# A graph-attention layer with a mixture of experts: the normalised rows and the weights' low halves go to GpSimd, x is loaded earlier

## The chip, the core and the metric

The kernel runs on one core of a Trainium2 chip. Its engines work side by side and meet through semaphores: TensorE (PE, matrix products), VectorE (DVE), ScalarE (ACT, with a table of functions that it must load), GpSimd (POOL, which here also issues the DMAs that convert types) and SyncE (SP, which here only issues DMAs). The metric is the device time of one execution in microseconds, lower is better. Before the change the median of three runs was 448.58 us (448.28 to 449.25).

## The reference, cut to what matters

```
x, adj : (4096,128) f32, (4096,4096) int32
def gnn(z):                                   # z = layernorm(x)
    h  = in2 @ W.T + b
    f1 = h @ w1 + b1;  f2 = h @ w2 + b2
    logits = f1[:, None] + f2[None, :]
    coefs = softmax(leaky_relu(logits, 0.01) + NEG_BIG * (adj == 0), axis=-1)
    return coefs @ z
def ffn(z):                                   # 8 experts, hidden 256
    p = softmax(z @ gate_w + gate_b);  cw = p kept at its two largest, else 0
    return sum over e of cw[:, e] * (gelu(z @ W1[e] + b1[e]) @ W2[e] + b2[e])
x = x + gnn(layernorm(x))
out = x + ffn(layernorm(x))
```

## The kernel before, in words

The 4096 rows of the output are handled in eight blocks of 512 rows, s = 0 to 7. A leaky ReLU inside an exponential splits into a maximum of two products, so a coefficient tile (128 columns of the graph by 512 rows of a block) is one DVE operation: the larger of a row word and a column scalar, times the mask (`c`, line 1152). There are 32 such tiles k = 0 to 31 for each block, in a ring of five. For each, TensorE multiplies the normalised rows with it in three f16 products (lines 1425 to 1427: high times high, high times low, low times high), as every f32 number is held as a high and a low f16 half.

**The masks.** `load_adj(s, par)` on POOL's queue (lines 481 to 486, issue line 485) loads a block of the adjacency in four transfers and makes bytes of the int32 on the way; blocks 0 and 1 come in eight finer parts (line 496, 32 transfers). DVE transposes each block in four `turn`s (line 869), the turns of block s+1 standing between the coefficients of block s; the first of them, after k = 4, waits for the whole transfer. There is room for two blocks, so `load_adj` waits for the turns of the block two before.

**Ahead of the first coefficient.** SP loads `in2`, POOL loads x by chunks of 32 rows (`x_j`). TensorE transposes `in2` (line 1309), makes the score columns f1, f2 (64 small products, line 1315), transposes b1 (line 1326) and makes the first five score rows (line 1332). ACT copies the transposed `in2` out into `x2`, which stands free till then, takes the square root for the first layernorm (line 641), and makes the first 16 normalised tiles `xin` (`normed`, line 646), the other 16 behind the first row words. DVE makes the statistics (lines 874 and 882), the maxima over all scores (lines 893 to 898), with an all-reduce over partitions on POOL in between (line 499), and the biases (lines 901 to 910); then ACT makes r and u (lines 652, 653), DVE the first values `yf` with u and their halves (lines 914 to 932). `xin` is needed for the mean row only: TensorE sums it into bank 3 (`row_sum`, line 1340: four sums ahead of the blocks, four after k = 4 to 7 of block 0), and DVE makes it into `all_rows` in block 1 (lines 1200 to 1203).

**POOL's queue after that** is one program order: the gate's halves (`split`, line 503), `load_adj(2)`, constants (lines 517 to 531), the low halves of the values (line 535) and of the row words (line 540), `load_adj(3)`, then for s = 4 to 7 `add_own(s-4)` (line 570, adds x to the attention rows), `low_rows(s-4)` (line 576) and `load_adj(s)`, and in block 2 the row filler `fill`, which SP stores three times (line 419). Then come the scatters of the routed rows (line 546).

**SP's queue**: x for the residual (`x2`, line 404) after the last score row, then the expert weights into `share3` (lines 409 to 411) after block 0 and `adj_in[0]`.

**Behind each block** (in the next one, s): ACT copies the sums out (lines 680, 682), DVE takes 1/sum after k = 6, ACT scales the attention rows (line 692), POOL adds x (line 570), DVE takes the statistics after k = 12 (line 961) and nmr after k = 18 (line 971), ACT normalises (line 711), POOL makes the low halves. In block 2 ACT also makes the high halves of the weights (lines 779 to 782) and DVE their low halves, eight operations of 512 columns behind k = 16 to 23 (line 1179) and one for b2 (line 1185). From 298 us on the experts run; the diff does not touch that.

Of the kernel before, what the change touches and what calls it, by code (L numbers as in the profile page):

```python
# [30 lines left out]
def gnn_moe_kernel(nc, x, adj, in2, gnn_w, gnn_b, gnn_w1, gnn_b1, gnn_w2, gnn_b2,  # L31
# [46 lines left out]
    AIDED = 5  # L78
    ITEMS = [("dense", j) for j in range(FIRST)] + [("tile", t) for t in range(NT)] + [("dense", j) for j in range(FIRST, ND)]
# [3 lines left out]
    with ExitStack() as ctx:  # L83
# [18 lines left out]
        w1h = sb("w1h", [P, E, H], F16)  # L102
        w1l = sb("w1l", [P, E, H], F16)
        w2hl = sb("w2hl", [P, E * FC, 2, D], F16)
# [20 lines left out]
        W_sb = sb("W_sb", [P, D])  # L125
# [23 lines left out]
        nmrs = sb("nmrs", [P, NK])  # L149
        st1 = sb("st1", [P, NK, 6])  # L150
        mv1 = sb("mv1", [P, NK, 2])
        sd1 = sb("sd1", [P, NK])
        rs1 = sb("rs1", [P, NK])
        all_rows = sb("all_rows", [P, D])
        oT = sb("oT", [P, ST])
        empty = sb("empty", [P, ST], F16)
# [16 lines left out]
        b1_sb = sb("b1_sb", [E * FC, P])  # L173
        b1T = sb("b1T", [P, E * FC])
        b2hl = sb("b2hl", [2, E * D], F16)
# [4 lines left out]
        before32 = sb("before32", [P, P])  # L180
# [30 lines left out]
        gr = share1[:, :]  # L211
        lg = gr[:, 0:256].rearrange("p (n e) -> p n e", e=E)
# [23 lines left out]
        past2 = gr[0:1, 3400:3400 + NT * E].rearrange("p (t e) -> p t e", e=E)  # L236
        tile_e2 = gr[0:1, 3700:3700 + NT]
# [5 lines left out]
        b2_raw = gr[0:1, 3072:3072 + E * D]  # L243
# [3 lines left out]
        in2T = x2[:, :, :].rearrange("p k d -> p (k d)")  # L247
# [7 lines left out]
        xn_in = sem("xn_in")  # L255
# [29 lines left out]
        nmrs_ready = sem("nmrs_ready")  # L285
# [12 lines left out]
        w_step = sem("w_step")  # L298
        wsplit = sem("wsplit")
# [89 lines left out]

        block = ctx.enter_context(nc.Block())  # L390
# [3 lines left out]
        def _(sp):  # L394
            half = NK // 2
            sp.dma_start(W_sb[:], gnn_w).then_inc(small_in, 16)
# [6 lines left out]
            sp.wait_ge(f1row_ready, NB)  # L403
            sp.dma_start(x2[:], x.rearrange("(n p) d -> p n d", p=P)).then_inc(xn_in, 16)
# [50 lines left out]
        def _(pool):  # L455
# [43 lines left out]
            pool.partition_all_reduce(all_max[:], part_max[:], P, RMAX).then_inc(amax_ready, 1)  # L499

# [14 lines left out]
            load_adj(2, 0)  # L515

            pool.memset(before32[:], 1.0).then_inc(pool_step, 1)
# [5 lines left out]
            pool.affine_select(out=before32[:], in_=before32[:], compare_op=ALU.is_ge, fill=0.0, base=-1,  # L523
# [6 lines left out]
            pool.tensor_copy(before16[:], before32[:])  # L530
            pool.tensor_copy(tile_no[:], tile_i[:]).then_inc(ranks_const, 1)

            for q in range(1, NK // 4):
                pool.wait_ge(yh_made, q + 1)
                pool.tensor_tensor(y_lo[:, 4 * q:4 * q + 4], yf[:, 4 * q:4 * q + 4], y_hi[:, 4 * q:4 * q + 4],
                                   ALU.subtract).then_inc(yl_made, 1)
            for b in range(1, NB):
                pool.wait_ge(ghi_made, b + 1)
                part = slice(ST * b, ST * b + ST)
                pool.tensor_tensor(g_lo[:, part], g_raw[b % 2], g_hi[:, part], ALU.subtract).then_inc(glo_made, 1)  # L540

            load_adj(3, 1)

# [20 lines left out]
            def add_own(s):  # L564

                part = slice(s * TS, s * TS + TS)
                pool.wait_ge(att_ready, s + 1)
                if s == 0:
                    pool.wait_ge(xn_in, 16)
                pool.tensor_tensor(x2[:, part], x2[:, part], xs[:], ALU.add).then_inc(xs_ready, 1)  # L570

            def low_rows(s):

                part = slice(s * TS, s * TS + TS)
                pool.wait_ge(xtok_ready, s + 1)
                pool.tensor_tensor(rows16[:, part, D:2 * D], xn2[:], rows16[:, part, 0:D], ALU.subtract).then_inc(xld_ready, 1)  # L576

            for s in range(4, NS):
                add_own(s - 4)
                low_rows(s - 4)  # L580
                load_adj(s, s % 2)
                if s == 5:
                    pool.wait_ge(wsplit, 2)
                    pool.memset(fill, 0.0).then_inc(pool_step, 1)
                    pool.wait_ge(pool_step, 11)
                    pool.iota(fill[:, :, D].bitcast(I32), [[P, YR * TP]], base=2 * N, channel_multiplier=1).then_inc(fill_made, 1)
            add_own(AIDED - 1)
            low_rows(AIDED - 1)
# [31 lines left out]
        def _(act):  # L620
# [4 lines left out]
                     (b1_sb[:], b1.rearrange("e (c f) -> (e c) f", c=FC)),  # L625
# [17 lines left out]
            def normed(k0, k1):  # L643

# [942 lines left out]
```

## Time and profile before

| | |
|---|---|
| median of three runs | 448.58 us (448.28 to 449.25) |
| the profiled execution | 448.87 us, of it 447.0 us span |
| PE busy | 366.7 us (82%) |
| DVE busy | 356.4 us (80%) |
| ACT busy | 199.7 us (45%) |
| POOL busy | 205.1 us (46%) |
| chain that ended last | DVE 45%, PE 25%, DMA 11%, ACT 8%, POOL 5%, issue 4% |

The span runs from the first to the last instruction. A busy share is a mean over stages with different limits. The chain of waits is followed back from the last instruction, at each step to what released it. A bracket at the end of a row of the timeline says how long the engine had stood idle before it and what ended that.

### The profile page before, as it was taken

Reading aid. Unit: us, or ns where it says so; the run is one execution under the profiler, and the core shown is the slowest. Engines: PE = TensorE matmul, PEld = TensorE weight load, DVE = VectorE, ACT = ScalarE, POOL = GpSimd, SP = SyncE. Lnnn points to the kernel's source line nnn. Section 1 sums busy time; section 2 is a strip of 40 time slices with the busy share of each in tenths; the row PEclk is TensorE's granted clock in tenths of the full one; section 3 lists DMA queues with packets and bytes.
Section 4 is the critical chain, followed back from the end, with each engine's and each line's share of the span. In section 5 each row is a group of like instructions: output and inputs, shape, how many; then the busy total and the mean of one; then the engine's idle time right before and its main releaser. Section 6 shows DMA issues by size and latency. Waiting matters only on the chain.

```text
span 447.0 us, 7343 instructions
## 1 busy us (share of the span) xinstructions
PE 366.7 (82%) x2446; PEld 191.2 (43%) x2446; DVE 356.4 (80%) x836; ACT 199.7 (45%) x355; POOL 205.1 (46%) x250
## 2 busy tenths in 40 slices
PE   2699599879886888989789889797769799989980
PEld 2693133233422423424134234244456566665650
DVE  0345969599899999999999999977658677765784
ACT  0708797422612212223222131347777766657740
POOL 8930456511211413112117673178005777787791
PEclk9999899999999999999999999998989999999997
DMA  5999999599995699999941110011501233327255
GB/s 182 213 107 105 105 105 106 116 199 174 139 106 47 57 126 195 144 131 149 106 39 54 44 54 30 9 54 44 151 1 56 82 101 100 93 69 213 67 156 144
DMA packets 48598, 46.67 MB, mean 104 GB/s; under 512 B 4801, under 2 KB 44497, under 8 KB 48306
## 3 DMA queue, kind: packets, MB, share of 16 engines
q0 software_dynamic: 21440, 26.19, 46.9%
q1 hardware_dynamic: 26370, 19.99, 16.8%
q8 instruction: 21, 0.34, 0.3%
q10 hardware_dynamic: 752, 0.02, 0.1%
q14 instruction: 15, 0.12, 0.1%
HBM read 82.92 MB, written 13.59 MB: 216 GB/s over the span
## 4 chain that ended last, share of the span: by engine, by line
DVE 45%; PE 25%; DMA 11%; ACT 8%; POOL 5%; issue 4%; SPq 0%; ACTq 0%; DVEq 0%
DVE c L1152 27%; DMA mask<-in_adj 7%; DVE maskT L869 5%; PE bank L1315 3%; DMA share<-in_L_gnn_inlayer 3%; POOL choice_y L561 3%; PE bank L1425 2%; PE bank L1426 1%; PE bank L1427 1%; PE bank L1474 1%; ACT share L646 1%; ACT maskT L741 1%; DVE share L901 1%; DVE st L961 1%; DVE x L1241 1%
## 5 line engine op out<-in xcount | busy, mean ns | idle before, releaser
L1152 DVE SCALAR_TENSOR_TENSOR c<-bank,r_word,maskT 128x512 f32<-128x512 f32 x256 | 176.8, 736 | 10.4 <-issue 5.3
L1425 PE MATMUL bank<-c,Y 128*128 128x512 f16 x256 | 100.9, 394 | 39.1 <-DVE c L1152 37.2
L1426 PE MATMUL bank<-c,Y 128*128 128x512 f16 x256 | 99.7, 389 | 0.0
L1427 PE MATMUL bank<-c,Y 128*128 128x512 f16 x256 | 99.4, 388 | 0.0
L561 POOL DMA_INDIRECT choice_y<-Y,mask x62 | 69.4, 1119 | 44.4 <-DVE Y L1222 27.0
L1425 PEld LDWEIGHTS bank<-c,Y 128*128 128x128 f16 x256 | 24.6, 96 | 116.4 <-DVE c L1152 99.1
L546 POOL DMA_INDIRECT sorted_x<-rows,share x48 | 48.3, 1007 | 32.1 <-DVE share L1112 18.2
L869 DVE STREAM_TRANSPOSE maskT<-mask 128x1024 uint32<-128x1024 uint32 x32 | 39.3, 1231 | 1.5 <-DMA mask<-in_adj 1.5
L1427 PEld LDWEIGHTS bank<-c,Y 128*128 128x128 f16 x256 | 24.6, 96 | 33.8 <-issue 0.8
L1228 DVE SCALAR_TENSOR_TENSOR maskT<-mask,maskT 128x1024 f16<-128x1024 f32 x16 | 21.1, 1318 | 21.3 <-ACT maskT L741 21.3
L576 POOL TENSOR_TENSOR rows<-xn,rows 128x512 f16<-128x512 f32 x5 | 6.3, 1255 | 55.9 <-ACT rows L714 55.9
L1426 PEld LDWEIGHTS bank<-c,Y 128*128 128x128 f16 x256 | 24.9, 97 | 11.9 <-issue 4.2
L806 ACT ACTIVATE g_row<-bank,b1T 128x256 f32<-128x256 f32 x62 | 26.0, 471 | 6.0 <-PE bank L1490 5.8
L485 POOL DMA_DIRECT2D mask<-in_adj x24 | 15.7, 663 | 26.2 <-DVE maskT L869 26.2
L1211 DVE TENSOR_SCALAR g_row<-g_row 128x512 f16<-128x512 f32 x31 | 13.7, 441 | 17.5 <-ACT g_row L806 12.8
L799 ACT ACTIVATE mask<-bank 128x512 f16<-128x512 f16 x31 | 18.5, 598 | 17.6 <-PE bank L1474 15.8
L735 ACT ACTIVATE mask<-bank,b1T 128x512 f32<-128x512 f32 x32 | 21.0, 685 | 11.1 <-PE bank L1414 11.1
L1525 PE MATMUL bank<-w2hl,maskT 128*128 128x128 f16 x128 | 24.1, 229 | 0.0
L1526 PE MATMUL bank<-w2hl,maskT 128*128 128x128 f16 x128 | 23.9, 228 | 0.0
L1527 PE MATMUL bank<-w2hl,maskT 128*128 128x128 f16 x128 | 23.8, 227 | 0.0
L1506 PE MATMUL bank<-w2hl,g_row 128*128 x124 | 22.7, 222 | 0.0
L1508 PE MATMUL bank<-w2hl,g_row 128*128 x124 | 22.4, 219 | 0.0
(231 smaller groups left out, 734.0 us busy)
## 6 DMA issues: line engine op xcount, KB each, us to landing
mask<-in_adj POOLq DMA_DIRECT2D x24, 512.0 KB, 19.8
mask<-in_adj POOLq DMA_DIRECT2D x32, 128.0 KB, 25.4
mask<-sorted_x SPq DMA_DIRECT2D x31, 132.0 KB, 2.2
sorted_x<-share SPq DMA_DIRECT2D x2, 1584.0 KB, 38.2
maskT<-choice_y SPq DMA_DIRECT2D x10, 256.0 KB, 4.6
share<-in_L_gnn_inlayer SPq DMA_DIRECT2D x2, 1024.0 KB, 9.8
share<-in_x POOLq DMA_DIRECT2D x8, 256.0 KB, 11.9
out<-x SPq DMA_DIRECT2D x8, 256.0 KB, 2.7
```

The source lines that it names most:

```text
L546: pool.indirect_dma_start(out=sorted_x, out_offset=bass.IndirectOffsetOnAxis(ap=slot_i[:, v, n:n + 1].bitcast(U32), axis=0), in_=rows[:, n ...
L561: pool.indirect_dma_start(out=choice_y, out_offset=bass.IndirectOffsetOnAxis(ap=xt_id[:, t % XR, i, D:D + 1].bitcast(U32), axis=0), in_=y_ ...
L806: ins = act.activation(h[:, t % 2, f], bank[:, HB[(FIRST + t) % 2], TW * f:TW * f + TW], ACT.Gelu, bias=b1T[:, bass.ds(experts[t] * FC + f ...
L869: dve.transpose(at32v[:, par, PS_ * p:PS_ * p + PS_, :].rearrange("p s w -> p (s w)"), mask32[:, par * NP + p]).then_inc(turned, 1)
L1152: dve.scalar_tensor_tensor(c[:, (s * NK + k) % CR].rearrange("p (s i) -> p s i", i=32), bank[:, WORDS[par], :].rearrange("p (s i) -> p s i ...
L1425: mm(bank[:, par, :], y_hi[:, k], hi, start=(k == 0), stop=False)
L1426: mm(bank[:, par, :], y_hi[:, k], lo, start=False, stop=False)
L1427: mm(bank[:, par, :], y_lo[:, k], hi, start=False, stop=(k == NK - 1)).then_inc(c_used, 1)
L1506: mm(y, hh_, w2h, start=False, stop=False)
L1525: mm(y, hh_, wh, start=False, stop=False)
L1526: mm(y, hh_, wl, start=False, stop=False)
L1527: ins = mm(y, hl_, wh, start=False, stop=(t == TS - 1 and f == FC - 1))
```

## The change

- `normed` runs on POOL (`tensor_scalar`, subtract the mean, times 1/sd): 16 tiles ahead of the all-reduce, 16 behind it. ACT loads the Exp table instead. `nmrs` is gone.
- The b1 transpose stands ahead of the score columns. Of the four first turns DVE makes one before the scores, the others behind the biases, behind the first row words and behind the second values.
- The in-block row sums stand after k = 6, 11, 18 and 23.
- The transposed `in2` lies in the place of the weights (`wts`), so `x2` is free, and SP loads x in two parts once the eighth mask part has landed.
- POOL's order is new: low values, `load_adj(2)`, low values and words, gate split, `load_adj(3)`, constants, then by block s = 1 to 5 `load_adj(s+2)`, `add_own(s-1)`, `low_rows(s-1)`.
- The weights are split in block 3 (`SPLIT_IN`): ACT scales in place, then makes the high halves; POOL makes the low halves in two operations of 2048 columns and one for b2, then the filler.
- Several small tiles share memory with others (`oT`, `gr`).

```
+    SPLIT_IN = 3
...
+        wts = sb("wts", [P, N])
...
-        in2T = x2[:, :, :].rearrange("p k d -> p (k d)")
+        in2T = wts[:]
...
-            sp.wait_ge(f1row_ready, NB)
-            sp.dma_start(x2[:], x.rearrange("(n p) d -> p n d", p=P)).then_inc(xn_in, 16)
+            sp.wait_ge(adj_part[7], 64)
+            for v, part in enumerate((slice(0, 2 * TS), slice(2 * TS, NK))):
+                sp.dma_start(x2[:, part], x.rearrange("(n p) d -> p n d", p=P)[:, part]).then_inc(xn_in[v], 16)
...
+            def normed(k0, k1):
+                for k in range(k0, k1):
+                    ins = pool.tensor_scalar(xin[:, k], x_j[:, k], mv1[:, k, 0:1], rs1[:, k:k + 1], ALU.subtract, ALU.mult)
+                    if k % 4 == 3:
+                        ins.then_inc(xin_made, 1)
+            pool.wait_ge(rs1_ready, 1)
+            normed(0, NK // 2)
             pool.wait_ge(pmax_ready, 1)
             pool.partition_all_reduce(all_max[:], part_max[:], P, RMAX).then_inc(amax_ready, 1)
+            normed(NK // 2, NK)
...
+            low_values(1)
+            load_adj(2, 0)
+            for q in range(2, NK // 4):
+                low_values(q)
+                if q in (4, 6):
+                    low_words(q // 2 - 1)
+            for b in range(3, NB):
+                low_words(b)
...
+            load_adj(3, 1)
+            pool.wait_ge(S_ready, 1)
...
+            for s in range(1, AIDED + 1):
+                if s > 1:
+                    if s + 2 < NS:
+                        load_adj(s + 2, s % 2)
+                add_own(s - 1)
+                if s == SPLIT_IN:
+                    pool.wait_ge(whi_made, 1)
+                    pool.tensor_tensor(w1l, w1raw, w1h, ALU.subtract).then_inc(wsplit, 1)
+                    low_rows(s - 1)
+                    pool.wait_ge(whi_made, 2)
+                    pool.tensor_tensor(w2hl[:, :, 1, :], w2raw, w2hl[:, :, 0, :], ALU.subtract).then_inc(wsplit, 1)
...
+                    pool.tensor_tensor(b2_low, b2_raw, b2hl[0:1], ALU.subtract).then_inc(b2_lo, 1)
+                    pool.memset(fill, 0.0).then_inc(pool_step, 1)
...
+                else:
+                    low_rows(s - 1)
...
-            act.wait_ge(nmrs_ready, 1)
-            normed(0, NK // 2)
+            act.activation(warm[:], eps[:], ACT.Exp)
...
-            normed(NK // 2, NK)
...
-                    if p == 1 and s == 2:
+                    if p == 1 and s == SPLIT_IN:
                         act.wait_ge(w_in, 32)
-                        act.activation(w1h[:], w1raw, ACT.Copy, scale=W_SCALE).then_inc(whi_made, 1)
-                        act.activation(w2hl[:, :, 0, :], w2raw, ACT.Copy, scale=W_SCALE).then_inc(whi_made, 1)
+                        act.activation(w1raw, w1raw, ACT.Copy, scale=W_SCALE).then_inc(w_scaled, 1)
+                        act.activation(w2raw, w2raw, ACT.Copy, scale=W_SCALE).then_inc(w_scaled, 1)
                         act.wait_ge(b2_in, 16)
-                        act.activation(b2hl[0:1], b2_raw, ACT.Copy, scale=W_SCALE).then_inc(b2_hi, 1)
+                        act.activation(b2_raw, b2_raw, ACT.Copy, scale=W_SCALE).then_inc(w_scaled, 1)
+                        act.wait_ge(w_scaled, 1)
+                        act.activation(w1h, w1raw, ACT.Copy).then_inc(whi_made, 1)
+                        act.wait_ge(w_scaled, 2)
+                        act.activation(w2hl[:, :, 0, :], w2raw, ACT.Copy).then_inc(whi_made, 1)
+                        act.wait_ge(w_scaled, 3)
+                        act.activation(b2hl[0:1], b2_raw, ACT.Copy).then_inc(b2_hi, 1)
...
-                    if s == 2 and 16 <= k < 24:
-                        v, q = (k - 16) // 4, k % 4
...
-                        ins = dve.scalar_tensor_tensor(lo, raw, W_SCALE, hi, ALU.mult, ALU.subtract)
...
+            pe.wait_ge(late_in, 16 * 5)
+            pe.transpose(bank[:, 3, 0:E * FC], b1_sb, ident[0:E * FC, 0:E * FC]).then_inc(b1_ready, 1)
             pe.wait_ge(in2t_act, NB)
...
-                    if first and 4 <= k < 8:
-                        ins = row_sum(k)
-                        if k == 7:
+                    if first and k in (6, 11, 18, 23):
+                        ins = row_sum(4 + (6, 11, 18, 23).index(k))
+                        if k == 23:
```

## Rows read from the trace of the kernel before

**Rows 1.** Chain of waits in order of time: start us, us, what.
```profile
20.20 13.81 PE bank L1315 x64
36.73 6.28 ACT share L646 x16
43.03 1.28 ACT L652
```

**Rows 2.** Timeline of DVE, start to block 1: start us, us, engine, line, operation.
```profile
25.71 2.22 DVE L882 BATCH_NORM_AGGREGATE mv<-st 128x2 f32<-128x6 f32 x32
...
38.90 0.15 DVE L893 COPY f_col<-bank 128x32 f32<-128x32 f32 x1
...
41.39 0.15 DVE L910 TENSOR_SCALAR bias_u<-all_max 128x1 f32<-128x1 f32 x1
...
44.89 0.20 DVE L914 COPY rows<-u_col 128x32 f32<-128x32 f32 x1 [2.20 <-ACT u_col L653]
...
51.08 6.04 DVE L1152 SCALAR_TENSOR_TENSOR c<-bank,r_word,maskT 128x512 f32<-128x512 f32 x9
...
91.34 1.23 DVE L869 STREAM_TRANSPOSE maskT<-mask 128x1024 uint32<-128x1024 uint32 x1
```

**Rows 3.** Busy time by 2 us stretch; last three columns: PEclk, DMA share, GB/s.
```profile
80.00:82.00 2.00, 2.00 (x9) 0.71 (x8) 1.38 (x3) 1.38 (x2) 0.00 (x0) 1.00 0.61 62
82.00:84.00 2.00, 2.00 (x5) 0.56 (x4) 0.00 (x0) 0.08 (x1) 1.28 (x1) 1.00 0.00 0
...
86.00:88.00 2.00, 0.77 (x4) 0.32 (x5) 1.58 (x3) 1.51 (x3) 2.00 (x3) 1.00 0.98 288
```

**Rows 4.** Line 496, mask parts issued from 13.8 to 19.7 us.
```profile
L496 POOL DMA_DIRECT2D mask<-in_adj x12: 542/543/544, 13.8 to 19.7; - x12
...
DMA to landing us min/median/max: 20.7/24.7/28.7
```

**Rows 5.** DMA queues from 160 to 164 us: packets, MB, share of 16 engines.
```profile
q0 software_dynamic: 351, 0.34, 90.3%
q1 hardware_dynamic: 350, 0.18, 22.1%
```

**Rows 6.** Timeline of DVE, block 2 (from 115.6) and block 3 (from 150.50).
```profile
120.50 1.25 DVE L869 STREAM_TRANSPOSE maskT<-mask 128x1024 uint32<-128x1024 uint32 x1 [1.51 <-DMA mask<-in_adj]
...
150.50 3.38 DVE L1152 SCALAR_TENSOR_TENSOR c<-bank,r_word,maskT 128x512 f32<-128x512 f32 x5
153.80 1.23 DVE L869 STREAM_TRANSPOSE maskT<-mask 128x1024 uint32<-128x1024 uint32 x1
...
161.39 0.86 DVE L961 BATCH_NORM_STATS2 st<-x 128x6 f32<-128x128 f32 x4
...
166.86 0.15 DVE L971 SCALAR_TENSOR_TENSOR nmr<-mv,rs 128x4 f32<-128x4 f32 x1
...
178.07 3.38 DVE L1152 SCALAR_TENSOR_TENSOR c<-bank,r_word,maskT 128x512 f32<-128x512 f32 x5
```

**Rows 7.** Timeline of ACT, blocks 2 and 3.
```profile
117.71 1.91 ACT L779 ACTIVATE w1h<-share 128x2048 f16<-128x2048 f32 x1
...
121.31 1.04 ACT L782 ACTIVATE b2hl<-share 1x1024 f16<-1x1024 f32 x1
...
151.95 0.77 ACT L682 ACTIVATE empty<-bank,ident,steep_e 128x512 f16<-128x512 f32 x1
156.45 1.14 ACT L692 ACTIVATE xs<-bank,rinv 128x128 f32<-128x128 f32 x4 [3.73 <-DVE rinv L941]
```

**Rows 8.** Timeline of POOL, from block 2 to the scatters.
```profile
137.18 1.65 POOL L576 TENSOR_TENSOR rows<-xn,rows 128x512 f16<-128x512 f32 x1 [11.54 <-ACT rows L714]
...
157.67 1.28 POOL L570 TENSOR_TENSOR x<-x,xs 128x512 f32<-128x512 f32 x1 [4.17 <-ACT xs L692]
169.49 1.16 POOL L576 TENSOR_TENSOR rows<-xn,rows 128x512 f16<-128x512 f32 x1 [10.54 <-ACT rows L714]
...
288.06 0.96 POOL L546 DMA_INDIRECT sorted_x<-rows,share  x1 [14.31 <-DVE share L1112]
```

More of the change, by code:

```diff
@@ L211, in gnn_moe_kernel @@
         gr = share1[:, :]
+        all_rows, before32 = (gr[:, w:w + P] for w in (P, 2 * P))
         lg = gr[:, 0:256].rearrange("p (n e) -> p n e", e=E)
@@ L254, in gnn_moe_kernel @@
         xj_in = [sem(f"xj_in{i}") for i in range(2)]
-        xn_in = sem("xn_in")
+        xn_in = [sem(f"xn_in{i}") for i in range(2)]
         w_in = sem("w_in")
@@ L298, in gnn_moe_kernel @@
         w_step = sem("w_step")
+        w_scaled = sem("w_scaled")
         wsplit = sem("wsplit")
@@ L497, in _, with low_values, low_words @@
                                        adj_v[s, q][:, PS_ * p:PS_ * p + PS_]).then_inc(adj_part[s * NP + p], 16)
+            def normed(k0, k1):
[5 more added lines that the diff above has]
+            normed(0, NK // 2)
             pool.wait_ge(pmax_ready, 1)
             pool.partition_all_reduce(all_max[:], part_max[:], P, RMAX).then_inc(amax_ready, 1)
+            normed(NK // 2, NK)
+            def low_values(q):
+                pool.wait_ge(yh_made, q + 1)
+                part = slice(4 * q, 4 * q + 4)
+                pool.tensor_tensor(y_lo[:, part], yf[:, part], y_hi[:, part], ALU.subtract).then_inc(yl_made, 1)
+            def low_words(b):
+                pool.wait_ge(ghi_made, b + 1)
+                part = slice(ST * b, ST * b + ST)
+                pool.tensor_tensor(g_lo[:, part], g_raw[b % 2], g_hi[:, part], ALU.subtract).then_inc(glo_made, 1)
+            low_values(1)
[6 more added lines that the diff above has]
+                low_words(b)
             splits = [0]
@@ L513, in _, with add_own, low_rows @@
             split(gate_sb[:], gate_hl[:, 0:E], gate_hl[:, E:2 * E], gate_split)
-            load_adj(2, 0)
-            pool.memset(before32[:], 1.0).then_inc(pool_step, 1)
+            def add_own(s):
+                part = slice(s * TS, s * TS + TS)
+                pool.wait_ge(att_ready, s + 1)
+                if s in (0, 2):
+                    pool.wait_ge(xn_in[s // 2], 16)
+                pool.tensor_tensor(x2[:, part], x2[:, part], xs[:], ALU.add).then_inc(xs_ready, 1)
+            def low_rows(s):
+                part = slice(s * TS, s * TS + TS)
+                pool.wait_ge(xtok_ready, s + 1)
+                pool.tensor_tensor(rows16[:, part, D:2 * D], xn2[:], rows16[:, part, 0:D], ALU.subtract).then_inc(xld_ready, 1)
+            load_adj(3, 1)
+            pool.wait_ge(S_ready, 1)
+            pool.memset(before32, 1.0).then_inc(pool_step, 1)
             pool.memset(earlier[:], 1.0).then_inc(pool_step, 1)
@@ L529, in _ @@
             pool.wait_ge(pool_step, 10)
-            pool.tensor_copy(before16[:], before32[:])
+            pool.tensor_copy(before16[:], before32)
             pool.tensor_copy(tile_no[:], tile_i[:]).then_inc(ranks_const, 1)
[L533 to L542, printed above, removed]
+            for s in range(1, AIDED + 1):
[9 more added lines that the diff above has]
+                    pool.tensor_tensor(w2hl[:, :, 1, :], w2raw, w2hl[:, :, 0, :], ALU.subtract).then_inc(wsplit, 1)
+                    pool.wait_ge(b2_hi, 1)
+                    pool.wait_ge(wsplit, 2)
+                    pool.tensor_tensor(b2_low, b2_raw, b2hl[0:1], ALU.subtract).then_inc(b2_lo, 1)
+                    pool.memset(fill, 0.0).then_inc(pool_step, 1)
+                    pool.wait_ge(pool_step, 11)
+                    pool.iota(fill[:, :, D].bitcast(I32), [[P, YR * TP]], base=2 * N, channel_multiplier=1).then_inc(fill_made, 1)
+                else:
+                    low_rows(s - 1)
             def place_row(v, n):
@@ L562, in place_choice @@
                                             in_=y_sb[:, t % YR, i], in_offset=None).then_inc(y_out[t % YR], 16)
[L564 to L588, printed above, removed]
             pool.wait_ge(filled, 48)
@@ L641, in _ @@
             act.activation(sd1[:], mv1[:, :, 1], ACT.Sqrt, bias=eps[:]).then_inc(sd1_ready, 1)
-            def normed(k0, k1):
-                for k in range(k0, k1):
-                    act.activation(xin[:, k], x_j[:, k], ACT.Identity, bias=nmrs[:, k:k + 1],
-                                   scale=rs1[:, k:k + 1]).then_inc(xin_made, 1)
-            act.wait_ge(nmrs_ready, 1)
-            normed(0, NK // 2)
+            act.activation(warm[:], eps[:], ACT.Exp)
             act.wait_ge(bias_ready, 1)
@@ L910, in _ @@
             dve.tensor_scalar(bias_u[:], F2, -1.0, Y_LIFT, ALU.mult, ALU.add).then_inc(bias_ready, 1)
-            turn(0, 2, 0)
+            turn(0, 1, 0)
             dve.wait_ge(ru_exp, 2)
@@ L932, in _ @@
             dve.tensor_tensor(g_lo[:, 0:ST], g_raw[0], g_hi[:, 0:ST], ALU.subtract).then_inc(glo_first, 1)
+            turn(0, 2, 0)
             row_chunk(1)
@@ L1300, in _ @@
             pe.wait_ge(brep_done, 1)
-            mm(bank[:, 4, 0:2], W_sb[:], w_col[:], start=True, stop=True)
+            mm(bank[:, 4, 0:2], W_sb, w_col[:], start=True, stop=True)
             mm(bank[:, 4, 2:4], b_rep, w_col[:], start=True, stop=True).then_inc(gc_done, 1)
```

79 lines of the change are left out of this document (30 added, 49 removed).

## The prediction

> **What bounds the kernel now.** I read the page's chain of waits first (shares by engine), then the same chain in order of time, then VectorE (DVE) alone, then the busy table in 2 us stretches for the DMA, and last the queues of ScalarE (ACT) and GpSimd (POOL) where the diff touches them. Three stretches matter.
>
> Up to 51 us nothing saturates: it is one chain of dependent steps. TensorE makes the 64 score columns until 34.0, but the chain then runs through ACT: 16 normalisations of 0.39 us (6.28 us), then a table load of 1.28 before the first Exp [rows 1]. DVE's chain from scores to biases starts only at 38.90 and ends at 41.54 (41.39 + 0.15), and the first coefficient is at 51.08 [rows 2].
>
> From 22 to 120 us the adjacency DMA is the second limit. It is busy without a break until shortly after 81, does nothing until shortly after 86 (busy share 0.61, 0.00, then 0.98 [rows 3]), then carries x, the weights and the fourth block, whose landing DVE awaits for 1.51 us at 120.50 [rows 6].
>
> From there to 297 us DVE bounds: it issues coefficients nearly back to back, and block s=2 is longer than s=3 by the weight split.
>
> **The change part by part.** The sum is made against the profiled execution, 448.87 us (span 447.0 and 1.87 around it); the median of the three runs, 448.58, is 0.29 lower, and I subtract that at the end.
>
> *Before the first coefficient.* The b1 transpose moves ahead of the score columns, so the Sqrt no longer waits for it; the statistics end at 27.93 (25.71 + 2.22 [rows 2]) and 1/sd is there near 28.6 (two small operations, estimated from the 0.15 to 0.20 of such rows). One mask turn (1.23) follows and is over before the scores at 34.0. Scores to biases takes 2.64 as now: 36.65 instead of 41.54. ACT has its Exp table already and nothing queued, so r and u (about half a microsecond) lie beside the turn now put there, to 37.9. From DVE's first use of u to the first coefficient is 6.19 (51.08 - 44.89 [rows 2]); one more turn comes in between (1.23). First coefficient: 37.9 + 6.2 + 1.2 = 45.3, 5.8 us earlier. The last turn needs the fourth mask part: the sixteenth of 32 transfers, issued near 17 and landing 24.7 later, 42 [rows 4]; the turn is at 44.1. TensorE's five score rows and four row sums still end near 46.5 and cost nothing more than that.
>
> POOL's normalisations are not in the trace. The nearest rows are its two-input operations of 512 columns, 1.16 to 1.28 us [rows 8]; a quarter of that, 0.29 per 128 columns, is one end, a whole 1.16 the other. I take 0.3, because these rows grow with their columns. Sixteen stand ahead of the all-reduce on POOL's queue: 28.6 + 16 x 0.3 = 33.4, in time for the maxima near 34.9; the cover ends at 0.39 each. The other sixteen end near 40, before the first low halves are due (44).
>
> *The third block's adjacency.* Block s=0 has the same work, so its end and the first turn of s=1 move from 91.34 [rows 2] to 85.5; up to 2.7 us earlier still if TensorE's and POOL's stalls at its start go too (between none and all; I take none, as it decides nothing). But that turn needs the third block, now landed by 81.2, and x is issued when the eighth part lands, sixteen transfers after 42: twelve took from 34.5 to 48.4 (13.8 + 20.7, 19.7 + 28.7 [rows 4]), 1.26 each, so at 62, and it moves wholly beside the third block. x is 2.10 MB; alone it moves 288 GB/s [rows 3], so it takes 7.3 us of saturated DMA. The third block lands at 88.5 and DVE waits for it: the turn comes at 88.5, 2.8 us earlier than now, not 5.8.
>
> The Trainium skill says (DMA: Bandwidth & Descriptors, "Issuing engines are not separate DMA queues") that transfers from different engines interleave on the same 16 engines, which speaks against loading x there. This trace agrees: POOL's queue and SP's queue move 351 and 350 packets in one 4 us stretch and together take 112% of the DMA [rows 5]. By the rule the sum is the one here; without it, it would be the second rival's.
>
> *The fourth block.* Its load moves ahead of the constants and behind seven low halves and the gate split, about 80 instead of 87; POOL is free then. The weights now wait on SP for the third block (88.5, were 85.5), needed only at s=3. The bytes ahead of the fourth block's landing are the same, and the idle 5.0 us of the DMA goes: 120.5 - 5.0 = 115.5. DVE reaches the turn 27.65 after the last one (120.50 - 1.51 - 91.34), at 116.15. So it comes at 116.2: gain 4.3.
>
> *Weight lows off DVE.* From its first turn to s=3, block s=2 takes 30.00 (150.50 - 120.50); the same stretch of s=3, without splits, 24.27 (178.07 - 153.80) [rows 6]. DVE loses 5.73: s=3 begins at 140.4 instead of 150.50.
>
> *Weights' high halves on ACT, now six operations in s=3.* ACT ran them in s=2 in three: 1.80 per 2048 columns, since two end 3.60 after the first start, and 1.04 for b2 [rows 7]. Now 4 x 1.80 + 2 x 1.04 = 9.3. ACT comes free of the previous block 2.2 into s=3 (151.95 + 0.77 - 150.50), so it ends at 11.4; the attention rows (1.14) are done at 12.55, POOL's add (1.28) at 13.9. DVE's statistics of these rows stand 10.9 into the block (161.39 - 150.50) and everything after them in the queue waits: 3.0 us lost. There was cover for the 4.6 us of before, not for this. With no stall (another engine late anyway) it is 0; I take 3.0, since DVE's rows leave it no slack there.
>
> *POOL's split.* One 2048-column operation is 4 x 1.16 = 4.6 us, from 13.9 to 18.5 in s=3, beside ACT's next normalisation; the second ends near 28. Its next duty, the low rows, is due near 22. The row filler is made about 33 into s=3 instead of 3 into it, one block later, and its three stores then share the DMA with two adjacency blocks; the scatter could wait some microseconds for them, but it idles 14.31 us later [rows 8]. Nothing.
>
 DVE's next such operation is due 5.47 after the statistics (166.86 - 161.39 [rows 6]), at 19.4, after the split's end at 18.5; at 1.65 per 512 columns the end would be 20.5 and the sum 1.1 worse.
>
> Sum: 4.3 + 5.7 - 3.0 = 7.0. 448.87 - 7.0 = 441.9, or 441.6 on the median. After s=3 all runs on as before, shifted.
>
> **The rivals.**
> 1. *The ACT work is hidden.* If DVE does not wait in s=3, the gain is 10.0: 438.6. For: ACT idles 3.7 us before the attention rows in s=3 now [rows 7], already counted. Against: 9.3 us do not fit.
> 2. *x costs the third block nothing.* It lands at 81.2, the turn is at 85.5, that of s=2 at 113.2 with its block there; gain 5.8 + 5.7 - 3.0 = 8.5: 440.1, to 437.4 if s=0 shortens. Against: the full DMA [rows 5].
> 3. *The DMA gap is not closed.* If SP's weights or the two streams cost as much elsewhere, the turn of s=2 stays at 120.5 and only 5.7 - 3.0 is left: 445.9. For: the weights now start later; against: all queues have work throughout.
> 4. *Slower: POOL's normalisations hold up the maxima.* Each microsecond beyond 0.39 x 16 delays the biases. Against the s=1 turn at 85.5 the gain of 7.0 is used up when it comes at 95.5, 10.0 late: (6.2 + 10.0) / 16 = 1.0 us each decides. At 1.16 they take 18.6, the turn is at 97.9, and the time 451.0. Against: it would make 128 columns as dear as 512.
> 5. *No change*: rival 3 with the lock and a slower POOL.
>
> **How the numbers follow.** Forecast 0.58 (its own range 440.2 to 443.4: the lock's 1.1, half a microsecond at the block boundaries), rival 1 0.10, rival 2 0.07, rival 3 0.12, rival 4 0.07, no change 0.06. The range, 438.5 to 446.0, goes from rival 1 to rival 3. A measurement of this kernel tells 0.2% (0.9 us) from no change. Faster: 0.58 + 0.10 + 0.07 + 0.12 = 0.87; the same 0.06; slower 0.07.
>
> **What would show it.** First coefficient near 45.3; DVE's first turn of s=1 idle on the adjacency DMA until about 88.5 (an idle of 3 to 5.5 us); DMA busy from 22 to 115 without a gap; the turn of s=2 near 116 with little wait; s=2 shorter by 5.7; DVE idle 3 us on POOL's add before the statistics of s=3; 16 POOL normalisations over before 35. Wrong if the turn of s=1 does not wait, if POOL's 128 columns cost over 0.4, or if s=3 shows no stall.

## The result: slower, and the profile after

The changed kernel takes 461.12 us (median of four runs, 459.87 to 462.65), the kernel before beside it 448.91 us (448.28 to 449.99): a ratio of 1.0271 (95% interval 1.0230 to 1.0311). The forecast was 441.6 us, the range 438.5 to 446.0: wrong in sign.

| profiled execution | before | after |
|---|---|---|
| time, of it span, us | 448.87, 447.0 | 462.65, 460.9 |
| POOL busy, us | 205.1 | 236.7 |
| DVE busy, us | 356.4 | 351.1 |
| share of POOL in the chain that ended last | 5% | 10% |
| share of DVE in it | 45% | 35% |
| first coefficient, us | 51.08 | 58.19 |
| first turn of s=1 | 91.34 | 106.78 |
| first turn of s=2 | 120.50 | 134.22 |
| first coefficient of s=3 | 150.50 | 158.36 |
| first coefficient of s=4 | 178.07 | 188.58 |

The POOL share of the chain doubled, so POOL's timeline ahead of the blocks comes first (start, duration, engine, line, operation; the bracket is the idle time ahead of the row and what ended it):

```profile
28.86 12.47 POOL L505 TENSOR_SCALAR share<-share,oT,rs 128x128 f32<-128x128 f32 x16 [2.73 <-DVE rs L916]
47.88 0.38 POOL L512 PARTITION_ALL_REDUCE all_max<-part_max  x1 [6.55 <-issue]
56.29 12.49 POOL L505 TENSOR_SCALAR share<-share,oT,rs 128x128 f32<-128x128 f32 x16 [8.03 <-issue]
68.75 1.15 POOL L519 TENSOR_TENSOR Y<-rows,Y 128x512 f16<-128x512 f32 x1
69.86 2.79 POOL L489 DMA_DIRECT2D mask<-in_adj  x4
```

Sixteen normalisations take 12.47 us, 0.78 each, where 0.3 was forecast. And there is idle time that ends "<-issue": 6.55 us ahead of the all-reduce and 8.03 behind it, in which POOL waits for nothing that the profile shows. The work and the two gaps together hold POOL from 28.86 to 68.78. DVE's timeline, which answers to [rows 2], shows who waits:

```profile
34.89 0.18 DVE L926 TENSOR_REDUCE part_max<-nf 128x1 f32<-128x32 f32 x1
48.30 0.16 DVE L929 TENSOR_TENSOR tmp<-c 128x1 f32<-128x1 f32 x1 [13.23 <-POOL all_max L512]
...
58.19 4.04 DVE L1180 SCALAR_TENSOR_TENSOR c<-bank,r_word,maskT 128x512 f32<-128x512 f32 x6
...
71.46 0.75 DVE L1180 SCALAR_TENSOR_TENSOR c<-bank,r_word,maskT 128x512 f32<-128x512 f32 x1 [7.25 <-PE bank L1440]
...
106.78 1.24 DVE L900 STREAM_TRANSPOSE maskT<-mask 128x1024 uint32<-128x1024 uint32 x1
```

The maxima are ready at 35.07 (34.89 + 0.18), the all-reduce begins at 47.88: 12.81 us. Then block 0 stalls, as PE needs the second group of low values (`y_lo`, line 519), which stands behind the second sixteen:

```profile
69.96 0.61 PE L1438 MATMUL bank<-c,Y 128*128 128x512 f16 x1 [6.58 <-POOL Y L519]
70.36 0.63 PE L1439 MATMUL bank<-c,Y 128*128 128x512 f16 x1
```

The matmuls behind this idle stretch are issued 0.43 us apart (from 76 us on 0.23): TensorE's granted clock is 0.50 of full speed from 68 to 72 us, its lower level of 1.2 GHz, and 1.00 from 76 to 80. So the stretch costs a little more than its length.

From the second block (s=1) on the change gains. The first turn of s=1 finds its block (no bracket on the row at 106.78), since DVE comes so late. From the first turn of s=2 to s=3 it takes 24.14 us (158.36 - 134.22), 5.86 less than in [rows 6]. Two new waits of DVE, in s=3 and in s=5:

```profile
158.36 3.39 DVE L1180 SCALAR_TENSOR_TENSOR c<-bank,r_word,maskT 128x512 f32<-128x512 f32 x5
...
172.02 0.87 DVE L989 BATCH_NORM_STATS2 st<-x 128x6 f32<-128x128 f32 x4 [2.69 <-POOL x L556]
...
188.58 3.39 DVE L1180 SCALAR_TENSOR_TENSOR c<-bank,r_word,maskT 128x512 f32<-128x512 f32 x5
...
222.00 1.25 DVE L900 STREAM_TRANSPOSE maskT<-mask 128x1024 uint32<-128x1024 uint32 x1 [1.47 <-DMA mask<-in_adj]
```

The account of the span, after minus before: +7.1 at the first coefficient; +8.3 in block 0 and the start of s=1, so +15.4 at its first turn (DVE's waits for TensorE in block 0 are 11.2 in place of 4.1, and one idle stretch ahead of s=1, ended by "issue", is 6.24 in place of 5.05 in every kernel with the change's order; no experiment took that one apart); -1.7 to the first turn of s=2 (before had a wait of 1.51 there); -5.9 to s=3; +2.7 in s=3; +1.5 in s=5 by the wait there; -0.5 from there to the expert stage and +2.4 in it. Sum +13.9.

### The profile page after: what moved, and what is told of

Its sections match the earlier page's. It is cut to its first block, busy times and chain, and to the rows that moved or that the text cites. A ratio compares the mean times of both kernels' runs of the same rounds, so it can differ in the third digit from the quotient of the medians.

```text
span 460.9 us, 7342 instructions
## 1 busy us (share of the span) xinstructions
PE 375.3 (81%) x2446; PEld 197.5 (43%) x2446; DVE 351.1 (76%) x826; ACT 191.9 (42%) x327; POOL 236.7 (51%) x285
## 4 chain that ended last, share of the span: by engine, by line
DVE 35%; PE 28%; POOL 10%; DMA 9%; issue 9%; ACT 7%; ACTq 0%; POOLq 0%
DVE c L1180 21%; DMA mask<-in_adj 6%; POOL share L505 5%; DVE maskT L900 4%; DMA share<-in_x 3%; PE bank L1487 2%; PE bank L1519 2%; ACT maskT L767 2%; PE bank L1438 2%; PE bank L1439 2%; PE bank L1440 2%; PE bank L1538 2%; PE bank L1501 2%; DVE maskT L1240 2%; PE bank L1503 2%
## 5 line engine op out<-in xcount | busy, mean ns | idle before, releaser
L1180 DVE SCALAR_TENSOR_TENSOR c<-bank,r_word,maskT 128x512 f32<-128x512 f32 x256 | 176.7, 739 | 17.9 <-PE bank L1440 11.2
L1438 PE MATMUL bank<-c,Y 128*128 128x512 f16 x256 | 102.7, 401 | 46.6 <-DVE c L1180 39.1
L1439 PE MATMUL bank<-c,Y 128*128 128x512 f16 x256 | 101.7, 397 | 0.0
L1440 PE MATMUL bank<-c,Y 128*128 128x512 f16 x256 | 101.5, 397 | 0.0
L619 POOL DMA_INDIRECT choice_y<-Y,mask x62 | 66.7, 1076 | 46.8 <-DVE Y L1234 30.0
L1438 PEld LDWEIGHTS bank<-c,Y 128*128 128x128 f16 x256 | 25.0, 98 | 120.3 <-DVE c L1180 87.5
L1440 PEld LDWEIGHTS bank<-c,Y 128*128 128x128 f16 x256 | 25.0, 98 | 35.1 <-issue 3.4
L1439 PEld LDWEIGHTS bank<-c,Y 128*128 128x128 f16 x256 | 25.3, 99 | 15.4 <-issue 6.4
L505 POOL TENSOR_SCALAR share<-share,oT,rs 128x128 f32<-128x128 f32 x32 | 25.0, 802 | 10.8 <-issue 8.0
L1223 DVE TENSOR_SCALAR g_row<-g_row 128x512 f16<-128x512 f32 x31 | 13.9, 447 | 18.2 <-ACT g_row L838 12.7
L761 ACT ACTIVATE mask<-bank,b1T 128x512 f32<-128x512 f32 x32 | 21.0, 685 | 13.9 <-PE bank L1426 13.9
L1540 PE MATMUL bank<-wts,maskT 128*128 128x128 f16 x128 | 26.2, 240 | 0.0
L1538 PE MATMUL bank<-wts,maskT 128*128 128x128 f16 x128 | 26.2, 240 | 0.0
L1539 PE MATMUL bank<-wts,maskT 128*128 128x128 f16 x128 | 26.2, 240 | 0.0
L556 POOL TENSOR_TENSOR x<-x,xs 128x512 f32<-128x512 f32 x5 | 6.4, 1272 | 34.8 <-ACT xs L718 34.8
```

The costliest lines, as they stand in the source:

```text
L505: ins = pool.tensor_scalar(xin[:, k], x_j[:, k], mv1[:, k, 0:1], rs1[:, k:k + 1], ALU.subtract, ALU.mult)
L619: pool.indirect_dma_start(out=choice_y, out_offset=bass.IndirectOffsetOnAxis(ap=xt_id[:, t % XR, i, D:D + 1].bitcast(U32), axis=0), in_=y_ ...
L1180: dve.scalar_tensor_tensor(by_sub(c[:, (s * NK + k) % CR]), by_sub(bank[:, WORDS[par], :]), r_word[:, k:k + 1], at[:, par, :, k // 4, k % ...
L1438: mm(bank[:, par, :], y_hi[:, k], hi, start=(k == 0), stop=False)
L1439: mm(bank[:, par, :], y_hi[:, k], lo, start=False, stop=False)
L1440: mm(bank[:, par, :], y_lo[:, k], hi, start=False, stop=(k == NK - 1)).then_inc(c_used, 1)
```

## The experiments

The expert stage, which no edit touches, varies from profile to profile by up to 3.6 us (see "Open" below). So the profiles are also compared at its start, DVE's first combining operation: 302.13 us before, 313.58 after.

**1. The same change, normalisations on ScalarE.** ScalarE makes the tiles as in the kernel before, and the Exp table is loaded behind the first sixteen; all else is the change.

```diff
-            pool.wait_ge(rs1_ready, 1)
-            normed(0, NK // 2)
             pool.wait_ge(pmax_ready, 1)
             pool.partition_all_reduce(...)
-            normed(NK // 2, NK)
...
+            act.wait_ge(nmrs_ready, 1)
+            normed(0, NK // 2)            # on ACT
             act.activation(warm[:], eps[:], ACT.Exp)
...
             g_words(0)
+            normed(NK // 2, NK)           # on ACT
```

> The change with all 32 normalised tiles back on ACT (16 between the square root and the Exp table load, 16 behind the first row words); POOL keeps only the all-reduce there. Theory A (the whole loss is the POOL queue ahead of the second values: 25 us of normalisations and two stretches of 6.5 and 8.0 us round the all-reduce): all-reduce at 35, first coefficient at 45.5, first turn of block 1 waits for the third adjacency block until about 88.5, 2.7 us stall in block 3, time 440 to 444. Theory B (the rest of the change loses by itself: x beside the third block, the split, late loads): 447 or more.

Measured: 443.96 us against 447.84, a ratio of 0.9911 (0.9876 to 0.9946). POOL's and then DVE's timeline:

```profile
33.47 0.39 POOL L505 PARTITION_ALL_REDUCE all_max<-part_max  x1 [7.36 <-DVE part_max L931]
43.14 1.16 POOL L511 TENSOR_TENSOR Y<-rows,Y 128x512 f16<-128x512 f32 x1 [9.28 <-DVE Y L958]
```

```profile
44.23 10.63 DVE L1185 SCALAR_TENSOR_TENSOR c<-bank,r_word,maskT 128x512 f32<-128x512 f32 x16
...
87.80 1.25 DVE L903 STREAM_TRANSPOSE maskT<-mask 128x1024 uint32<-128x1024 uint32 x1 [5.83 <-DMA mask<-in_adj]
...
153.04 0.87 DVE L994 BATCH_NORM_STATS2 st<-x 128x6 f32<-128x128 f32 x4 [2.69 <-POOL x L548]
```

The all-reduce now begins when the maxima are there (33.16 + 0.17), and the expert stage starts at 295.23. So the normalisations on POOL cost 16 to 17 us (by the two ratios and by the two medians), and the rest of the change gains 4. POOL's next arithmetic waits 9.28 us for DVE here, so this trace can't show whether a gap lies behind this all-reduce too.

**2. The all-reduce first, then all 32 tiles on POOL.**

```diff
+            pool.wait_ge(pmax_ready, 1)
+            pool.partition_all_reduce(...)
             pool.wait_ge(rs1_ready, 1)
             normed(0, NK // 2)
-            pool.wait_ge(pmax_ready, 1)
-            pool.partition_all_reduce(...)
             normed(NK // 2, NK)
```

> The change with the all-reduce ahead of all 32 normalisations on POOL. Theory C (the late maxima are the loss: they came 13 us late): first coefficient near 45.5, time near 448. Theory A (the length of POOL's queue is the loss, wherever the all-reduce stands): the all-reduce comes at 35, but 8 us and 25 us of normalisations follow, so TensorE gets its row sums at 56 and the second low values at 68; block 1 starts at 100 to 102 and the time is 459 to 462.

Measured: 459.14 us, a ratio of 1.0252 (1.0196 to 1.0308) to the kernel before. POOL:

```profile
34.51 0.39 POOL L510 PARTITION_ALL_REDUCE all_max<-part_max  x1 [8.36 <-DVE part_max L926]
42.88 24.95 POOL L505 TENSOR_SCALAR share<-share,oT,rs 128x128 f32<-128x128 f32 x32 [7.99 <-issue]
67.75 1.20 POOL L519 TENSOR_TENSOR Y<-rows,Y 128x512 f16<-128x512 f32 x1
```

The first coefficient comes at 44.78, and almost nothing is won: POOL's first low values still end at 68.95, and block 0 waits there (10.68 and 7.80 us of DVE's idle). Late maxima alone are not the loss; the length of POOL's queue is (theory A).

**3. The first sixteen on ScalarE, the second on POOL behind the all-reduce.** The edit is that of the first experiment without its last line; POOL keeps `normed(NK // 2, NK)`, and the row sums wait for each engine's tiles by a semaphore of its own.

> The change with the first 16 normalised tiles on ACT and the second 16 on POOL behind the all-reduce. Theory A: all-reduce at 35, the tiles on POOL from 43.4 to 55.9, the low values of the second group at 57 against 49.4 needed, so block 1 starts 7 to 8 us later than with all on ACT, near 86; half of it hides behind the third block's landing at 88.5; time 443 to 447. Theory C: as with all on ACT, 440 to 444.

Measured: 448.08 us, a ratio of 0.9988 (0.9952 to 1.0024), 4 more than with all on ScalarE. POOL starts the sixteen at 43.78 (8.20 "<-issue" behind the all-reduce) and the low values at 56.42; DVE idles 7.83 us for it. So the sixteen behind the all-reduce cost 4 us by themselves (5.7 at the start of the expert stage, 300.96), less than their stall, since the first turn of s=1 then no longer waits for its block. Theory A had the place right and the size too small: that turn comes at 93.82, not near 86, and the time is 1 us above its range.

**4. Four forms of the instruction**, eight tiles each: two constants; one column pointer (an operand with one number for each partition, as the mean is); (all-reduce); a plain copy; two column pointers as in the change. The first 24 tiles are not the normalised rows, so this kernel leaves the mean row out and serves for the prices alone.

```diff
+                    if form == 0: ins = pool.tensor_scalar(xin[:, k], x_j[:, k], 0.25, 1.5, ...)
+                    elif form == 1: ins = pool.tensor_scalar(xin[:, k], x_j[:, k], rs1[:, k:k + 1], None, ...)
+                    elif form == 2: ins = pool.tensor_copy(xin[:, k], x_j[:, k])
```

> The change with four forms of POOL operation of 128 columns in place of one, eight tiles each, so the mean row is wrong: two constants; one column pointer; a plain copy; two column pointers as in the change. If the column pointers make the 0.78 us, the first and third cost about 0.3 and the second 0.5 to 0.8. If it is the two arithmetic steps, the first costs 0.78 and the second and third 0.3 to 0.5. If it is POOL's cost of starting an operation, all cost 0.7 to 0.8.

Measured (451.56 us, one run):

```profile
28.66 4.95 POOL L506 TENSOR_SCALAR share<-share 128x128 f32<-128x128 f32 x8 [2.40 <-DVE rs L925]
33.59 4.67 POOL L508 TENSOR_SCALAR share<-share,rs 128x128 f32<-128x128 f32 x8
45.21 0.38 POOL L520 PARTITION_ALL_REDUCE all_max<-part_max  x1 [6.95 <-issue]
45.48 2.01 POOL L510 COPY share<-share 128x128 f32<-128x128 f32 x8
56.43 6.25 POOL L512 TENSOR_SCALAR share<-share,oT,rs 128x128 f32<-128x128 f32 x8 [8.94 <-issue]
```

0.62, 0.58, 0.25 and 0.78 us a tile; none of the three expectations holds whole. Two column pointers add 0.16 to two operations with constants; the large step is from a copy to any arithmetic of `tensor_scalar` (0.25 to 0.58). And the gap behind the all-reduce is not the all-reduce's own tail: copies run at once, the gap comes ahead of the first arithmetic.

**5. One tile on POOL, thrown away**, ahead of the all-reduce; ScalarE makes all 32.

```diff
+            pool.wait_ge(rs1_ready, 1)
+            pool.tensor_scalar(spare[:], x_j[:, 0], mv1[:, 0, 0:1], rs1[:, 0:1], ALU.subtract, ALU.mult)
             pool.wait_ge(pmax_ready, 1)
             pool.partition_all_reduce(...)
```

> All 32 normalised tiles on ScalarE, and GpSimd makes one more tile, thrown away, with the same instruction ahead of the all-reduce. It ends near 29.5 us, and the maxima are ready near 33.3. Theory A (a fixed cost of 6.5 us between such an instruction and the all-reduce, begun as soon as the instruction is done): the all-reduce starts at 36.0, 2.6 us late. Theory B (the same cost, begun only when the maxima are there): at 39.9. Theory C (the idle time came from sixteen instructions in a row, not from the change of kind): at 33.5, no loss.

Measured: 441.3 us (one run). POOL:

```profile
28.86 0.84 POOL L506 TENSOR_SCALAR spare<-share,oT,rs 128x128 f32<-128x128 f32 x1 [2.75 <-DVE rs L922]
36.09 0.38 POOL L508 PARTITION_ALL_REDUCE all_max<-part_max  x1 [6.39 <-issue]
```

The gap does not grow with the number of tiles, 6.39 us for one as 6.55 for sixteen, and it runs from the end of the arithmetic (29.70), not from the maxima (34.88 here): theory A. Its 1.2 us of delay are then lost in the wait for the third block, whose turn comes at 88.14 instead of 87.80. The low time is no gain of the edit: the expert stage starts at 295.64, 0.4 later than in experiment 1, and then takes 143.9 us in place of 147.5.

**6. Wider and two-input forms** in place of the change's, here shortened. The sixteen tiles behind the all-reduce are not the normalised rows, so this kernel too leaves the mean row out.

```diff
+ pool.tensor_tensor(xin[:, k:k + 4], x_j[:, k:k + 4], mv1[:, k:k + 4, 0:1].to_broadcast([P, 4, D]), ALU.subtract)   # 2, then 2 that multiply
+ pool.tensor_tensor(xin[:, k], x_j[:, k], mv1[:, k, 0:1].to_broadcast([P, D]), ALU.subtract)                        # 8, then 8 that multiply
  (all-reduce)
+ pool.tensor_scalar(xin[:, k:k + 4], x_j[:, k:k + 4], 0.25, 1.5, ...)                                                 # 2
+ pool.tensor_scalar(xin[:, k:k + 4], x_j[:, k:k + 4], mv1[:, k, 0:1], rs1[:, k:k + 1], ...)                         # 2
```

> The change as it is, but GpSimd's tiles are made by other forms: the first eight as subtract and multiply over 512 columns with the column repeated along the row, the next eight the same over 128 columns; behind the all-reduce eight with two constants over 512 columns and eight with two column pointers of one tile over 512 columns (these sixteen aren't the normalised rows, so the mean row is wrong). Theory A (each instruction has a fixed cost and little per column): 512 columns take 0.8 to 1.3 us in every form, against 0.62 to 0.78 for 128. Theory B (the cost goes by columns): tensor_scalar of 512 columns takes 2.4 to 3.1 us, and the two-input form of 128 columns 0.3 us against 1.2 of 512.

Measured (452.61 us, one run):

```profile
28.72 2.04 POOL L505 TENSOR_TENSOR share<-share,oT 128x512 f32<-128x512 f32 x2 [2.58 <-DVE rs L923]
30.73 2.89 POOL L507 TENSOR_TENSOR share<-share,oT 128x128 f32<-128x128 f32 x8
...
45.49 0.38 POOL L516 PARTITION_ALL_REDUCE all_max<-part_max  x1 [6.90 <-issue]
54.20 3.90 POOL L518 TENSOR_SCALAR share<-share 128x512 f32<-128x512 f32 x2 [8.33 <-issue]
58.09 4.13 POOL L520 TENSOR_SCALAR share<-share,oT,rs 128x512 f32<-128x512 f32 x2
```

Two inputs: 1.02 us for 512 columns, 0.36 for 128. `tensor_scalar`: 1.95 to 2.06 for 512, 0.62 to 0.78 for 128 (experiment 4). Neither expectation held whole: the cost goes by columns over a small fixed part, and a column of `tensor_scalar` with two operations costs twice one of the two-input form: (1.95 - 0.62) / 384 = 3.5 ns against (1.02 - 0.36) / 384 = 1.7. Even the cheapest form, subtract and multiply over 512 columns, is 2 x 1.02 / 4 = 0.51 us a tile: sixteen take 8.2 us where the forecast had cover for 6.2 (16 x 0.39), and the gap stays.

**7. The weight split spread, the seventh block issued earlier**, on top of experiment 1.

```diff
                     if p == 2 and not first:
                         post_b(s - 1)
+                        if s == SPLIT_IN - 1:   # scale w1raw, w2raw, b2_raw in place
+                        if s == SPLIT_IN:       # copy them to w1h, w2hl, b2hl
-                    if p == 1 and s == SPLIT_IN:   # all six
...
                     pool.tensor_tensor(w2hl[:, :, 1, :], w2raw, ...)
+                    load_adj(s + 3, (s + 1) % 2)
                     pool.wait_ge(b2_hi, 1)
```

> All 32 normalised tiles on ScalarE as in the first experiment, and further: ScalarE scales the weights in place behind the attention rows of s=2 (4.9 us of work in its 5.8 us of idle there) and makes the high halves behind those of s=3 (4.8 us in 3.4 to 5.8), so that nothing stands ahead of the attention rows; GpSimd issues the seventh adjacency block ahead of the low halves of b2 and the filler, 5 us earlier. Theory A (what the first experiment still loses is the weight split ahead of the attention rows, 2.69 us, and the seventh block's late issue, 1.74 us): both waits go, the blocks end 4.4 us earlier and the time is 439.5 us against 443.96. Rival B (another engine is late anyway, or ScalarE's work is late for the square root of s=3): a new wait of 1 to 3 us at the statistics or at nmr in s=2 or s=3, and 441 to 444.

Measured: 438.05 us, a ratio of 0.9779 (0.9754 to 0.9805). The statistics of s=3 and the first turn of s=5 wait no more (DVE, no brackets):

```profile
150.68 0.86 DVE L994 BATCH_NORM_STATS2 st<-x 128x6 f32<-128x128 f32 x4
...
199.07 1.24 DVE L903 STREAM_TRANSPOSE maskT<-mask 128x1024 uint32<-128x1024 uint32 x1
```

ScalarE ends the scaling at 123.96 and its next square root, at 125.21, waits for DVE's statistics as before. The expert stage starts at 290.64, 4.6 us earlier than in experiment 1, where theory A had 4.4; that the time is 1.4 us below its 439.5 is a shorter expert stage (146.1 us).

**8. Three quarters of x behind the third block**, on top of experiment 1.

```diff
             sp.wait_ge(adj_part[7], 64)
-            (both parts of x)
+            load_x(0)
...
             sp.wait_ge(adj_in[0], 64)
+            load_x(1)
             sp.dma_start(w1raw, ...)
```

> All 32 normalised tiles on ScalarE, and the second part of x (1.5 of its 2 MB) is loaded behind the third adjacency block instead of beside it. Theory A (x takes the third block's bandwidth, 7.3 us for its 2.1 MB): the third block lands 5.5 us earlier, the first turn of s=1 is at 82.3 us instead of 87.80, with almost no wait; the gain lasts as far as the fourth block has landed by the first turn of s=2, which comes at 109.8 us if it has (wait 0, time 438.5) and as before at 115.2 if not (wait 5.4, time 444). Rival B (the third block is late for another reason, such as its own issue): the turn stays at 87 to 88 and the time at 444.

Measured: 439.85 us, a ratio of 0.9817 (0.9778 to 0.9855). The wait for the third block shrinks from 5.83 to 1.91 us:

```profile
84.60 1.25 DVE L905 STREAM_TRANSPOSE maskT<-mask 128x1024 uint32<-128x1024 uint32 x1 [1.91 <-DMA mask<-in_adj]
```

It lands 3.2 us earlier, not 5.5: three quarters of x cost the block less than their share of saturated DMA. One reason shows in experiment 1: the second part of x is issued at 62.5 and lands 27.7 us later, at 90.2, behind the block at 87.8, so not all of it moves beside the block. What is gained lasts, since the fourth block is not waited for in s=2: the expert stage starts at 291.96, 3.3 us earlier than in experiment 1.

**9. Both together**, x behind the weights.

> The last two changes together: ScalarE makes all 32 normalised tiles, its weight work is spread over s=2 and s=3, the seventh adjacency block is issued earlier, and three quarters of x are loaded behind the third block, here behind the weights. Theory A (the waits removed are independent, the DMA has room behind the third block): the first turn of s=1 comes at 84.6 us with about 2 us of wait, as in the run with x later, no wait on a block follows in s=2 or s=5, and the time is 438.05 - 3.2 = 434.9 us. Rival B (what is gained at the third block is lost at the fourth or at the weights, which now come with less lead): a wait of 2 to 4 us at the first turn of s=2 or at ScalarE's scaling in s=2, and 437 to 439.

Measured: 435.13 us (433.62 to 436.18), a ratio of 0.9692 (0.9660 to 0.9723) to the kernel before: it beats both kernels. The first turn of s=1 is at 84.92 after 1.76 us, and no DVE wait on a block follows: theory A. The expert stage starts at 287.34, 7.9 us earlier than in experiment 1, the sum of the two gains.

## Why the prediction was wrong

**The step that failed** is the one on POOL's normalisations: "I take 0.3, because these rows grow with their columns. Sixteen stand ahead of the all-reduce on POOL's queue: 28.6 + 16 x 0.3 = 33.4, in time for the maxima near 34.9". Two things were wrong in it.

*The price.* 0.78 us, not 0.3: the sixteen end at 41.33, 6.26 us past the maxima. The nearest rows [rows 8] were two-input operations; growth with the columns was right, but a column of `tensor_scalar` with two operations costs twice as much, over a fixed part of 0.2 to 0.35 us (what 128 columns leave over at that rate; experiments 4 and 6).

*A term that was not in the sum.* 6.55 us between the last normalisation and the all-reduce, and 8.03 us behind it. 6.26 + 6.55 = 12.8 us make up the first coefficient's delay against the forecast, 58.19 for 45.3. The second gap and the second sixteen (8.03 + 12.49) hold the low values back until 68.75 and make DVE's waits in block 0 7.1 us longer, where the prediction had "The other sixteen end near 40".

The gap behind the all-reduce could be read before, in POOL's timeline of the kernel before, which I read only where the diff's own lines were:

```profile
39.79 0.39 POOL L499 PARTITION_ALL_REDUCE all_max<-part_max  x1 [13.65 <-DVE part_max L898]
48.25 0.27 POOL L506 TENSOR_SCALAR gate_sb<-gate_sb 128x8 f32<-128x8 f32 x1 [8.07 <-issue]
```

Nobody waited for the gate's split, so 8.07 us of "issue" cost nothing there. The gap ahead of the all-reduce had no row: POOL's last arithmetic there ends at 4.15 us, and it had idled 13.65 us by then; experiment 5 shows that the gap runs during such a wait.

What the gaps are is not shown by any row (in the changed kernel the only DMA packets in them are those of POOL's own mask loads); what is shown is that each has nearly the same length in every kernel, and comes when POOL goes from arithmetic to the all-reduce and back. The Trainium skill (GPSIMD Engine Reference, "Instruction dispatch") says that the first call of newly loaded code on GpSimd pays for loading it, about 6 us, with no instruction visible in a profile. The 6.39 to 6.95 us ahead of the all-reduce come near that figure; the 8.0 to 8.9 us on the way back are longer. No run shows that code is loaded in them, so the cause of the gaps stays open. I had not weighed that rule.

**The rival that happened** is the fourth, by its place, POOL ahead of the maxima. Its formula was too short: at 0.78 us it gives (12.5 - 6.2) = 6.3 of the 10.0 us that it could lose, still a gain. By that working the gaps decided the sign; no run has the price without the gaps.

**What was right**, read from experiment 1, in which this step is taken away:

- First coefficient: 45.3 forecast, 44.23.
- First turn of s=1: 88.5 forecast, as x delays the third block; 87.80, with 5.83 us of wait. The mechanism holds (experiment 8), its terms do not: three quarters of x cost 3.2 us in the turn, by the forecast's rate 5.5, and x does not move "wholly beside the third block". With only the first quarter beside it the turn still comes at 84.60, 3.4 behind the forecast's landing at 81.2 without x, where the rate gives 1.8; so that 87.80 came so near 88.5 is partly luck.
- First turn of s=2: 116.2 forecast, 115.24, and no wait.
- s=2 shorter by 5.73: 5.86 in the changed kernel. The DMA had no gap left from 60 to 120 us in experiment 1; in the changed kernel it had a short one near 62 and one of 8 us from 93, as the third block lands near 92 and the weights and the fourth block are issued at 100.56 and 103.51, behind DVE's and POOL's late work. Busy time of the changed kernel in 4 us stretches (last three columns: TensorE's clock, DMA share, GB/s):

```profile
92.00:96.00 4.00, 4.00 (x14) 1.37 (x13) 3.71 (x5) 0.00 (x0) 0.00 (x0) 1.00 0.18 19
96.00:100.00 4.00, 4.00 (x14) 1.37 (x13) 0.00 (x0) 1.58 (x3) 1.28 (x1) 1.00 0.00 0
```

The same view of experiment 1, where [rows 3] had a share of 0.00 from 82 to 84:

```profile
80.00:84.00 4.00, 4.00 (x25) 2.28 (x24) 1.90 (x5) 0.00 (x0) 3.11 (x13) 0.78 1.09 200
84.00:88.00 4.00, 0.57 (x3) 0.06 (x1) 0.20 (x1) 0.00 (x0) 0.00 (x0) 1.00 1.09 204
```

- ScalarE's split in s=3: a stall of 3.0 forecast, 2.69, at the place named (the six operations sum to an end at 2.2 + 9.3 = 11.5, not 11.4; the 13.9 that follows is right).
- The filler's lateness: harmless for the scatters, as forecast; but it stands ahead of the seventh block's load on POOL (190.46, behind the filler's last instruction at 190.23), which I had not followed. That is the 1.47 us in s=5 (1.74 in experiment 1).

Up to the expert stage experiment 1 gains 302.13 - 295.23 = 6.9 us, and the forecast's sum was 7.0. That it fits so well is partly luck: the wait of 1.74 in s=5 that the forecast lacked is nearly made up by s=2 (its turn 1.0 early) and by the smaller stall in s=3 (0.3). What then parts the 443.96 measured from the 441.6 forecast is the expert stage, 147.5 us in that profile for 144.9 before, where the forecast had "all runs on as before, shifted". And "tells 0.2% (0.9 us)" was too fine: the 95% intervals of the ratios here reach 0.3 to 0.6% to either side.

**Open**: the expert stage. From its first combining operation on DVE (302.13 before, 313.58 after) to the end it takes 144.9 us before, 147.3 after and 143.9 to 147.5 in the experiments, without a change in its code. In the 40 us from there TensorE's granted clock averages 0.91 of full speed before and 0.79 after. Over the eleven profiles the stage takes 147.3 and 147.5 us at 0.79, 144.7 to 146.2 at 0.83, 145.1 and 146.3 at 0.87, and 143.9 to 145.2 at 0.91, so it tends to be longer where the clock is lower, with some overlap; what sets the clock was not tried.

## What to carry to other kernels

Before work is moved to an engine that also runs an operation of another kind (here GpSimd's all-reduce), look in its own timeline for idle time that ends in "issue" around that operation: it may be a fixed cost that nobody waits for as yet. Price the instruction by its own form: on GpSimd a column of `tensor_scalar` with two operations took twice the time of one of the two-input operation. And where a transfer is moved up beside another that is waited for, only what is needed soon should go there (experiment 8: 3.2 us).

## What the runs showed of the hardware

- GpSimd, f32, 128 partitions (experiments 4 and 6, one profile each; 0.78 also in the changed kernel): 128 columns take 0.25 us (copy), 0.36 (two inputs), 0.58 (`tensor_scalar`, one operation with a column pointer), 0.62 (two operations, constants), 0.78 (two operations, column pointers); 512 columns 1.02 (two inputs) and 1.95 to 2.06 (`tensor_scalar`, two operations).
- Arithmetic, then the partition all-reduce: 6.39 to 6.95 us of idle time in four kernels, after two-input operations as after `tensor_scalar`, counted from the end of the arithmetic also while the all-reduce still waits for its input. Back to arithmetic: 7.99 to 8.94 us. A plain copy right behind the all-reduce ran without a gap (experiment 4).
